# Residual loads and stores on ScalarE's queue, and other slots for the next batch's first q/k products

### Which function is being tuned?

```python
x = x.reshape(16, 512, 1024)                       # 16 batches, 512 channels, 1024 tokens, fp32
xt = x.transpose(0, 2, 1)
q, k, v = split((xt @ W_qkv + b_qkv).reshape(16, 1024, 8, 192))   # 8 heads of 64
attn = softmax(q @ k.T * 64 ** -0.5)
y = (attn @ v) @ W_out + b_out + xt                # the residual
y = y.transpose(0, 2, 1)
g = relu6(w_guide @ mean(y, tokens))               # a gate per batch and channel
g = relu6((w_fuse @ g - mean) / sqrt(var + eps) * gamma + beta)
out = y + g[:, :, None]
```

### What does the change do?

The stores and loads of `acc`, with their waits, move from SyncE's program into ScalarE's, to the same slots. In head 7 the six parts (two matmuls each) of the next batch's first q/k product move from slots 11 to 15 (two parts in slot 15) to slots 9 to 14, one in each. The other edits of the diff only write tables in another way.

```diff
 QK_EARLY_AT = {11: (0,), 12: (1,), 13: (2,), 14: (3,), 15: (4, 5)}
+QK_LAST_AT = {9: (0,), 10: (1,), 11: (2,), 12: (3,), 13: (4,), 14: (5,)}
...
-        if h + 1 == HEADS and u in QK_EARLY_AT:
-            yield from (("qk", 0, 0, part) for part in QK_EARLY_AT[u])
+        if h + 1 == HEADS and u in QK_LAST_AT:
+            yield from (("qk", 0, 0, part) for part in QK_LAST_AT[u])
...
 # in SyncE's program
-            def load_acc(b, m):
-                sp.dma_start(acc[:, m, :], x_v[b][:, m, :]).then_inc(acc_loaded[m], 16)
-            def store(b, m):
-                sp.wait_ge(y_done, b * CK + m + 1)
-                sp.dma_start(out_v[b][:, m, :], acc[:, m, :]).then_inc(stored[m], 16)
...
-                    if prev and (h, u) in STORE_AT:
-                        store(b - 1, STORE_AT[h, u])
-                    if (h, u) in ACC_AT:
-                        m = ACC_AT[h, u]
-                        if prev:
-                            sp.wait_ge(stored[m], b * 16)
...
-                        load_acc(b, m)
...
 # in ScalarE's program
+            def store(b, m):
+                act.wait_ge(y_done, b * CK + m + 1)
+                act.dma_start(out_v[b][:, m, :], acc[:, m, :]).then_inc(stored[m], 16)
+
+            def load_acc(b, m, prev):
+                if prev:
+                    act.wait_ge(stored[m], b * 16)
...
+                act.dma_start(acc[:, m, :], x_v[b][:, m, :]).then_inc(acc_loaded[m], 16)
...
                     if prev and (h, u) in ADD_GATE_AT:
                         add_gate(b - 1, ADD_GATE_AT[h, u])
+                    if prev and (h, u) in STORE_AT:
+                        store(b - 1, STORE_AT[h, u])
+                    if (h, u) in ACC_AT:
+                        load_acc(b, ACC_AT[h, u], prev)
...
 # in TensorE's program
-                    if has_next and h + 1 == HEADS and u in QK_EARLY_AT:
-                        for part in QK_EARLY_AT[u]:
+                    if has_next and h + 1 == HEADS and u in QK_LAST_AT:
+                        for part in QK_LAST_AT[u]:
                             shared(("qk", 0, 0, part), b + 1)
```

More of the change, by code:

```diff
@@ L34 @@
 QK_EARLY_AT = {11: (0,), 12: (1,), 13: (2,), 14: (3,), 15: (4, 5)}
-QK_AT = {i: (1, i) for i in range(QK_PARTS)}
+QK_LAST_AT = {9: (0,), 10: (1,), 11: (2,), 12: (3,), 13: (4,), 14: (5,)}
+QK_AT = {0: (0,), 1: (1,), 2: (2,), 3: (3,), 4: (4,), 5: (5,)}
 QK_LOW = (1, 1)
@@ L41 @@
 MAX_UNITS = 2 * KT
-MAX_AT = {4 + i: i for i in range(12)}
-MAX_LATE_AT = {i: 12 + i for i in range(4)}
+MAX_AT = {4 + i: (i,) for i in range(12)}
+MAX_LATE_AT = {i: (12 + i,) for i in range(4)}
 SHIFT1_AT, SHIFT0_AT = 5, 13
 COPY1_AT, COPY0_AT = 1, 9
[L49 to L57, removed]
+OUT_SLOTS = {(0, 0): ((3, 7), (3, 8), (3, 9), (3, 10)), (0, 1): ((4, 7), (4, 8), (4, 9), (4, 10)),
+             (1, 0): ((5, 7), (5, 8), (5, 9), (5, 10)), (1, 1): ((6, 7), (6, 8), (6, 9), (6, 10)),
+             (2, 0): ((7, 0), (7, 1), (7, 2), (7, 5)), (2, 1): ((7, 6), (7, 8), (7, 9), (7, 10))}
+TAIL_SLOTS = {(3, 0): ((0, 7), (0, 8), (0, 9), (0, 10)), (3, 1): ((1, 7), (1, 8), (1, 9), (1, 10))}
+OUT_AT, TAIL_OUT_AT = ({at: (*of, m) for of in slots for m, at in enumerate(slots[of])}
+                       for slots in (OUT_SLOTS, TAIL_SLOTS))
+SUM_SPLIT = (9, 18)
+DEN = (12, 22)
+RCP = (15, 25)
+BOTTOM = (15, 19)
+JOIN = (16, 20)
+NORM = (19, 29)
+RES = (23, 32)
 X_LOAD_AT = {6: (7, 8, 13), 7: (0, 7)}
@@ L92, in beside @@
     if u in MAX_LATE_AT:
-        items.append(("max", h, MAX_LATE_AT[u]))
+        items += [("max", h, i) for i in MAX_LATE_AT[u]]
     if u in MAX_AT and h + 1 < HEADS:
-        items.append(("max", h + 1, MAX_AT[u]))
+        items += [("max", h + 1, i) for i in MAX_AT[u]]
     if u == SHIFT1_AT:
@@ L100, in beside @@
     if u in QK_AT and h + 1 < HEADS:
-        items.append(("qk", h + 1, *QK_AT[u]))
+        items += [("qk", h + 1, 1, part) for part in QK_AT[u]]
     if u in QK_EARLY_AT and h + 2 < HEADS:
@@ L528, in attention @@
                         keep_gate_w()
-                    if prev and (h, u) in STORE_AT:
-                        store(b - 1, STORE_AT[h, u])
-                    if (h, u) in ACC_AT:
-                        m = ACC_AT[h, u]
-                        if prev:
-                            sp.wait_ge(stored[m], b * 16)
-                        elif m == 0:
-                            sp.wait_ge(w_lo_done, CK + 1)
-                            sp.wait_ge(b_ps, 1)
-                        load_acc(b, m)
             def seam(b):
@@ L572, in _ @@
             spread_rcp(BATCH - 1, HEADS - 1, 1)
[L573 to L576, removed]
         @block.gpsimd
@@ L701, in add_gate @@
                                      bias=y2[:, 3, m:m + 1]).then_inc(y_done, 1)
+            def store(b, m):
[4 more added lines that the diff above has]
+                    act.wait_ge(stored[m], b * 16)
+                elif m == 0:
+                    act.wait_ge(w_lo_done, CK + 1)
+                    act.wait_ge(b_ps, 1)
+                act.dma_start(acc[:, m, :], x_v[b][:, m, :]).then_inc(acc_loaded[m], 16)
             def qk(b, h, half):
@@ L854, in _ @@
                 add_gate(BATCH - 1, m)
+                store(BATCH - 1, m)
+            for m in range(CK):
+                act.wait_ge(stored[m], BATCH * 16)
         @block.vector
```

### Where does the old version spend its time?

How to read it: one execution, slowest core, us unless ns; L and a number is a source line. 1 busy time by engine, 2 the same in 40 slices (tenths; PEclk the granted TensorE clock), 3 DMA queues, 4 the chain that set the end, 5 groups by cost and what they waited for, 6 DMA issues and landing times.

```text
span 4458.8 us, 79782 instructions
## 1 busy us (share of the span) xinstructions
PE 4147.0 (93%) x17448; PEld 3206.9 (72%) x17448; DVE 3527.1 (79%) x6097; ACT 3166.5 (71%) x5893; POOL 3169.0 (71%) x2504
## 2 busy tenths in 40 slices
PE   7999999999999999999999999999999999999997
PEld 5777777777777777777777777777777777777775
DVE  6878878788787887878878788787887878788786
ACT  5767767678676786767767677676776767777676
POOL 3867867678676785767867678676786767767676
PEclk9999999999999999999999999999999999999998
DMA  3323223232232322323223232232322323232231
GB/s 102 71 61 93 58 55 95 63 87 59 60 89 66 86 57 66 83 66 89 61 65 79 62 93 63 66 79 57 95 60 71 81 57 88 64 77 73 60 86 50
DMA packets 243790, 322.81 MB, mean 72 GB/s; under 512 B 107952, under 2 KB 109488, under 8 KB 243248
## 3 DMA queue, kind: packets, MB, share of 16 engines
q1 hardware_dynamic: 225968, 285.37, 25.4%
q10 hardware_dynamic: 17280, 31.46, 2.2%
HBM read 113.26 MB, written 34.60 MB: 33 GB/s over the span
## 4 chain that ended last, share of the span: by engine, by line
PE 61%; DMA 12%; DVE 10%; issue 8%; ACT 6%; SPq 1%; POOL 1%; DVEq 1%; ACTq 0%; POOLq 0%
PE ps_p L1130 11%; PE ps_p L1162 8%; PE ps_s L1192 8%; PE ps_s L1193 7%; PE ps_o L1211 7%; PE ps_o L1206 7%; PE ps_p L1113 6%; DMA k_twice<-q_both 4%; PE ps_s L1149 4%; DMA q_shift<-q_shift 3%; DVE top_half L934 3%; ACT p_raw L781 3%; DVE ps_t L989 2%; DVE acc L952 2%; DMA rcp_dram<-rcp_sp 1%
## 5 line engine op out<-in xcount | busy, mean ns | idle before, releaser
L607 POOL TENSOR_TENSOR p_lo<-p_raw,p_hi 128x512 fp32r<-128x512 f32 x1792 | 2289.7, 1291 | 822.4 <-ACT p_raw L781 779.9
L934 DVE TENSOR_REDUCE top_half<-ps_p 128x1 f32<-128x512 f32 x2048 | 1407.2, 687 | 482.4 <-PE ps_p L1162 468.3
L767 ACT ACTIVATE p_hi<-ps_s 128x512 fp32r<-128x512 f32 x2048 | 1223.8, 598 | 664.5 <-PE ps_s L1193 633.9
L989 DVE TENSOR_TENSOR ps_t<-ps_t,p_raw 128x512 f32<-128x512 f32 x1536 | 1062.3, 692 | 83.7 <-ACT p_raw L781 75.0
L781 ACT ACTIVATE p_raw<-ps_s 128x512 f32<-128x512 f32 x1792 | 1067.2, 596 | 2.3 <-POOL p_lo L607 1.1
L1192 PE MATMUL ps_s<-q_both,k_twice 128*128 128x512 f32 x2048 | 825.6, 403 | 121.1 <-DMA q_shift<-q_shift 92.1
L1162 PE MATMUL ps_p<-k_twice,q_both 128*128 128x512 f32 x2048 | 843.3, 412 | 97.9 <-DMA q_both<-qk_low 30.5
L1211 PE MATMUL ps_o<-p_lo,vv 128*128 128x512 f32 x2048 | 819.7, 400 | 28.3 <-POOL p_lo L607 27.8
L1206 PE MATMUL ps_o<-p_hi,vv 128*128 128x512 f32 x2048 | 818.8, 400 | 0.0
L1193 PE MATMUL ps_s<-q_shift,k_low 65*128 65x512 f32 x2048 | 817.5, 399 | 0.0
L1162 PEld LDWEIGHTS ps_p<-k_twice,q_both 128*128 128x128 f32 x2048 | 389.3, 190 | 313.1 <-DVE acc L952 98.6
(11 more groups left out here) (105 smaller groups left out, 5433.1 us busy)
## 6 DMA issues: line engine op xcount, KB each, us to landing
k_twice<-q_both SPq DMA_DIRECT2D x512, 128.0 KB, 2.3
acc<-in_x_dram SPq DMA_DIRECT2D x66, 512.0 KB, 6.2
k_low<-qk_low SPq DMA_DIRECT2D x256, 128.0 KB, 2.3
q_both<-qk_low SPq DMA_DIRECT2D x256, 128.0 KB, 2.2
q_shift<-q_both SPq DMA_DIRECT2D x256, 128.0 KB
side<-rcp_dram SPq DMA_DIRECT2D x256, 128.0 KB, 3.3
out_dram<-acc SPq DMA_DIRECT2D x64, 512.0 KB, 2.9
gate_w<-in_x_dram ACTq DMA_DIRECT2D x75, 256.0 KB, 2.8
```

The lines of the kernel that those rows point to most:

```text
L607: nc.gpsimd.tensor_tensor(out=p_lo[:, g % LO_BUFS, :], in0=p_raw[:, g % RAW_BUFS, :], in1=p_hi[:, g % HI_BUFS, :].bitcast(F32), op=ALU.sub ...
L767: nc.scalar.activation(p_hi[:, g % HI_BUFS, :], ps_s[:, g % SCORE_BANKS, :], ACT.Exp, scale=SCALE).then_inc(p_hi_done, 1)
L934: nc.vector.tensor_reduce(out=top_half[:, 4 * half + block, kh:kh + 1], in_=side_bank(("max", h, i)), op=ALU.max, axis=AX_X).then_inc(max_ ...
L989: nc.vector.tensor_tensor(out=p_sum[:, :] if kt == KT - 1 else ps_t[:, :], in0=ps_t[:, :], in1=p_raw[:, g % RAW_BUFS, :], op=ALU.add).then ...
```

### What were the times without the change?

| | before |
|---|---|
| time, median of 3 runs | 4485.78 us (4483.15 to 4486.73) |
| the profiled execution | 4460.62 us |
| its span | 4458.8 us |
| TensorE busy (matmuls) | 4147.0 us, 93% |
| VectorE, ScalarE, GpSimd busy | 79%, 71%, 71% |
| ScalarE busy from 1502 to 1522 us (head 2) | 18.99 of 20 us |
| distance from one matmul's start to the next at full clock, around 1520 to 1530 us | 0.23 us |
| landing of an `acc` load (512 KB), median | 6.2 us |
| landing of `q_both<-qk_low` (128 KB), median | 2.2 us |

### What happened to the run time?

New time over old: 1.0069, so slower.

The kernel after takes 4512.19 us (median of 4 runs, 4507.47 to 4518.19) against 4484.47 us for the kernel before in the same comparison. The ratio is 1.0069, with a 95% interval of 1.0053 to 1.0086: slower by 0.7%, where a gain was forecast. The profiled executions lie further apart: spans of 4505.7 and 4458.8 us, 47 us. Part of that gap is the spread between executions: the profiled execution of the kernel before was 24 us shorter than its median, that of the kernel after only 5 us. What follows reads from these two executions where the time goes.

The account below looks back on a forecast made before the run. TensorE was taken as the bound, busy 93% of the span, ScalarE close behind. Gains of 4.2 us per batch (63 us over 15 batches) less 15 x 1.8 us left 36 us saved: 4450 us, range 4400 to 4490.

Parts of the forecast that it names:

- the old wait: TensorE's wait for the shift row behind the residual's loads: loads leaving 4 to 7 us earlier give back 2.9 us per batch.
- ScalarE issues transfers cheaply: Eight issues per batch of about 0.35 us mostly hide behind queued activations; half a us of ScalarE delay per batch expected.
- what the earlier loads do to the key transfers: Earlier loads collide with the next head's key transfers, with about 1.3 us to spare; about 1 us new waiting per batch.
- strongest way to the other side: Stall moves from row to key transfers, ScalarE's queue loses 1.5 us per batch, seam 0.6: 4517 us; slower: chance 0.14.
- The second step: the seam: Four matmuls ahead of the last slot's scores delay exponentials and evacuation up to 0.9 us; the 2.01 us wait grows 0.3.
- The third: the clock: After the shift-row pause TensorE's granted clock is 0.67 for 4 us; removing the pause gains some 1.3 us per batch.

### Why was the prediction wrong?

**The main cause.** The change gained nothing because each of its halves makes TensorE wait longer, in sum, for the small transfers of q and k between partitions. Moving the loads and stores to ScalarE alone made the kernel 0.27% slower (ratio 1.0027), and moving the q/k products to slots 9 to 14 alone 0.56% (1.0056); together 0.69%. In the first of these halves the four loads of 512 KB leave 5 to 6.5 us earlier and land in the middle of the next head's key transfers. A wait of 3.2 us per batch for the shift row (`q_shift`) is traded for one of 4.9 us for the low part of q (means of 16 batches; 2.90 and 5.19 us in the batch around 1540 us). That these loads make the new wait is shown by taking away their bytes: cut to an eighth, with every issue left in its place on ScalarE, it was gone, the old one stayed away, and the kernel ran at 0.983 of before. In the other half the last scores come four matmuls later, about 0.9 us, and the chain of transfers at the seam starts that much later. From its first issue to TensorE's matmul it takes as long as before, 8.6 us before and 8.7 us with this half alone, so the wait at the seam grows from 2.0 to 3.05 us. Two us of that wait are the x loads (cut to an eighth they left 0.9 us), but the chain that they slow is as long in the kernel before, so they do not make the growth.

**Right: the old wait was named correctly.** The prediction said that the wait for the shift row in slot (3,8) comes from the residual's loads in front of it, that the loads would leave 4 to 7 us earlier, and that the wait would go. They left 5 to 6.5 us earlier, and it went: the waits for this row fell from 92.1 us in 46 to 43.1 us in 30, 49 / 16 = 3.1 us per batch, where 2.9 was expected. That is one wait in each of the 16 batches.

**Right: ScalarE issues transfers cheaply.** An issue takes 0.34 to 0.38 us and overlaps with its activations, and TensorE's waits for the exponentials stayed where they were (19.9 and 20.4 us over the run). The prediction had set half a us per batch for it. With the residual's loads cut to an eighth, which keeps every issue and every semaphore wait on ScalarE, the kernel was 1.7% faster than before.

**The step that failed first: what the earlier loads do to the key transfers.** The prediction saw the collision and gave it "about 1 us per batch of new waiting". It measured 4.9 us on average, 5.19 in the batch around 1540 us. It counted 1.3 us to spare for a single transfer of 2.3 us. But the chain has two stages, each slowed. SyncE waits for `k_twice` and only then issues `q_both<-qk_low`: 7.7 us after `k_twice` in place of 2.9, and that one lands in 4.0 in place of 2.3. That is 6.5 us more, against 1.3 us to spare, which gives the 5.2 us of this batch. From about 1537 to 1546 us the transfer engines are almost full (DMA share 0.93 and 1.02 from 1537 to 1545), and whatever is issued in that time lands late. The prediction's strongest way to the other side began with this outcome, that the stall only moves from the row to the keys, and being slower at all was given a chance of 0.14. Its 4517 us is near the 4512.19 measured partly by luck: it had the moved stall as large as the old one and 1.5 us per batch lost on ScalarE's queue, which no run shows.

This is also where the Trainium skill bears on it. The page "DMA: Bandwidth & Descriptors", section "Issuing engines are not separate DMA queues", says that transfers started by different engines run on the same 16 DMA engines and interleave, and that issuing from several engines saves only the sequencer's issue time. The runs agree in this: early loads made a wait in slot (3,4) whichever engine issued them, 4.7 us on average by ScalarE and 3.9 us by SyncE. The section "Queues, rings and completion order" adds that each engine takes turns between queues packet by packet. The landings fit that, but no run here shows single packets, and the loads left at slightly different times: with one queue `k_twice` landed in 2.6 us and the transfer behind all loads in 7.5; with two, in 5.3 to 6.2 and in 3.6 to 4.0.

**The second step: the seam.** The prediction had the direction and the delay right (four matmuls more ahead of the last scores, so up to 0.9 us later) but let only 0.3 us of it reach the wait. All of it did: `k_twice` left 0.9 to 1.0 us later, counted from the seam's first v product, the chain behind it took as long as before, and the wait grew by 0.9 us in the kernel after and 1.0 us with this half alone. The evacuation, which the prediction followed, was not what held `k_twice`: it came 0.7 us later, but SyncE first sends the reciprocals of the last denominators, and these came 0.9 us later.

**The third: the clock.** It was counted as a gain of 1.3 us per batch, on the assumption that no long pause remained. In the profiled executions it was a loss of about that size: TensorE was busy 19.0 us longer with the same 17448 matmuls, 1.3 us for each of 15 batches. Behind the new wait the granted clock averages 0.52 for 4 us and 0.85 for the next 4, where it was 0.58 and 0.93 behind the old one. Behind the seam's wait the first 4 us average 0.76 and no longer 0.84.

The account of the two profiled executions, in us over the run:

| | before | after | difference |
|---|---|---|---|
| waits for the shift row | 92.1 | 43.1 | -49.0 |
| waits for the low part of q | 30.5 | 122.2 | +91.7 |
| waits for `k_twice` | 23.3 | 26.6 | +3.3 |
| waits for GpSimd | 27.8 | 9.8 | -18.0 |
| TensorE busy | 4147.0 | 4166.0 | +19.0 |
| sum of these | | | +47.0 |
| span | 4458.8 | 4505.7 | +46.9 |

Of the 91.7 us about 78 are the new waits and 13 the seam's. The waits for GpSimd shrink as it catches up in the new pause: in 10 of the 16 batches of the kernel before, one of 0.7 to 1.2 us stood 4 to 5 us ahead of the old wait, and none stands there in the kernel after. The medians lie only 27.7 us apart, so some of these terms are smaller in other executions; which ones the profiles do not tell.

### What carries over to other kernels?

Before moving a large transfer, list every small transfer on the critical chain that is issued while it is in flight, and count each stage of such a chain as slowed, not its last stage alone. Changing the issuing engine can change the time of issue, and here that decided who waits: the same loads on the same engine, three to four slots later, turned a ratio of 1.003 into 0.991. Work moved ahead of the last item of a stage makes that item later, and where TensorE already waits for the chain that hangs on it, the whole delay is added to the wait: four matmuls moved ahead, about 0.9 us, cost 1.0 us at each seam and more through the clock. Before blaming nearby traffic for a grown wait, compare the chain's start and its length one by one.

### What did the runs show of the hardware?

A transfer of 128 KB between partitions, whose median landing is 2.2 to 2.3 us over a run, took 4.0 to 7.7 us among four loads of 512 KB, with the DMA share at 0.93 to 1.02 and about 260 to 290 GB/s moved. Issuing the loads from a second engine did not bring the small transfers through: all of them were slow, while with a single queue and one load ahead of it `k_twice` landed in 2.6 us and the last transfer, behind all four loads, in 7.5. Since the loads left at slightly different times in the two kernels, how much of this difference the queues make stays open.
